# Attention and merged message stage of a four-layer graph network: h of the edge ends made by ScalarE from kept x rows with two columns, in a reordered step

## The chip, the cores and the metric

One core of a Trainium2 chip runs the whole program in one launch. The metric is the device time of that launch in microseconds (us). The engines are TensorE (PE), VectorE (DVE), ScalarE (ACT), GpSimd (POOL) and SyncE (SP, which here only issues transfers). GpSimd issues the indirect transfers (gathers and adds by index), SP nearly all others.

## What is computed

Four graph layers on 50,000 nodes of 128 values and 25,000 edges (padded to 25,088, 49 groups of 512). Each layer normalizes x per row to h = relu(layernorm(x)) and adds a layer's result to x. The first two matter here:

```python
h = jnp.maximum(_layernorm(x, axis=-1), 0.0)
x = x + _L0_gnn_ref(h, beta, edge_index)      # attention over edges and a self loop
h = jnp.maximum(_layernorm(x, axis=-1), 0.0)
x = x + _L1_gnn_ref(h, edge_index, edge_attr_4, ...)
# inside L0: alpha = exp(beta * cos(h[row], h[col]) - max), out = segment_sum(alpha * h[col]) / segment_sum(alpha)
# inside L1: messages = relu([h[src], h[dst], e] @ W1 + b1) @ W2 + b2; agg = segment_sum(messages, dst); a gated update
```

## The kernel before

The first two stages run one after the other over the 49 edge groups. P is 128 partitions, T = 4 edges of a group per partition, D = 128; the 2T = 8 rows of "edge ends" are the four sources and four targets.

`edges_attention` (names att_...) gathers the x rows of both ends (x_ends) by GpSimd's indirect loads, makes their standard deviation and its inverse (inv) and offset (off) on VectorE, h = relu(x * inv + off) on ScalarE, the weights, and the weighted rows, which TensorE sums over equal keys; GpSimd adds them to the table agg0 (rows of 130: 128 sums, the weights' sum, the count). SP stores x_ends and h of each group to the DRAM tensors ends_x and ends_h in `keep`, behind h_ready. At its start ScalarE's queue clears agg0, 13 transfers of up to 2 MB, and GpSimd's first add waits for that.

`edges_message1` (names msg_...) does, per group g, the second layer's messages, and the node sums of two groups of nodes beside them. All its engines walk through the groups in program order with semaphores between them; `e` is the parity of the group. For group g:

- SP loads the indices and keys (`index_loads`, L197 and L198), he and xe (the kept h and x of the ends, L593 and L594), then x and agg0 rows of two node groups (L573, L574), and stores node rows (L580). The index load waits for the index work of the group two back.
- GpSimd gathers the table rows of both ends (a_ends, L284) and adds the message sums of the group four back (L264), in turn, two adds then four gathers.
- TensorE: `node_sum(g-1, 0)` (p_n, L854, L855); `end_sums(g)` (p_num, L867 and L868: table rows plus w_self times he); `sum_equal(g-2)` (L240, key sums of messages, p_sum); `node_sum(g-1, 1)`; transposes of u (L901, L902); `to_messages(g-1)` (L876); p_hid (L911 to L913).
- VectorE: division of the end sums plus xe (`divide`, L625, x1e), statistics, inverse, offset, node sums, and last the index work (L211 on).
- ScalarE: `hidden(g-1)` (L759); degrees (L805, L777); the deviations (L769); u (L820, eight rows); `sums_out(g-2)` (L765, copies p_sum to out); node rows nh (L786); the flipped copies src_t and dst_t (L829, L830).

```python
                pe.wait_ge(ends_in[e], 32 * (half(k, s) + 1))
```

stands in `end_sums` before: the end sums wait for the gathers and for the two loads of kept rows.

Of the kernel before, what the change touches and what calls it, by code (L numbers as in the profile page):

```python
# [13 lines left out]
P = 128  # L14
# [281 lines left out]
def edges_attention(nc, c, x, idx_d, row_d, table, groups, targets_all, own_clears, clears, weights_in, ends_x,  # L296
                    ends_h):
# [5 lines left out]
    x_ends = sc.sb("x_ends", [P, 2, 2 * T, D])  # L303
    x_src, x_dst = x_ends[:, :, 0:T, :], x_ends[:, :, T:2 * T, :]
    x_kept, h_kept = sc.sem2("x_kept"), sc.sem2("h_kept")
# [4 lines left out]
    inv = sc.sb("inv", [P, 2, 2 * T])  # L310
    off = sc.sb("off", [P, 2, 2 * T])
# [23 lines left out]
    with nc.Block(no_gpsimd_drain=True) as block:  # L335
        @block.sync
        def _(sp):
            def keep(g, s):
                sp.wait_ge(h_ready, g + 1)
                sp.sem_inc(sc.ticks, 1)  # L340
                sp.dma_start(block_of(ends_x, g), x_ends[:, s, :, :].rearrange("p j d -> p (j d)")
                             ).then_inc(x_kept[s], 16)
                sp.dma_start(block_of(ends_h, g), h[:, s, :, :].rearrange("p j d -> p (j d)")
                             ).then_inc(h_kept[s], 16)

            def step(g, k, s):
# [12 lines left out]
            for s in range(2):  # L359
                sp.wait_ge(x_kept[s], 16 * ((groups + 1 - s) // 2))  # L360
                sp.wait_ge(h_kept[s], 16 * ((groups + 1 - s) // 2))
# [73 lines left out]
        def _(act):  # L435
# [25 lines left out]
            def step(g, k, s):  # L461
# [6 lines left out]
                if past(g, 2):  # L468
                    act.wait_ge(dot_ready, g - 1)
                    act.wait_ge(h_kept[s], 16 * k)  # L470
# [33 lines left out]
def edges_message1(nc, c, ends_x, ends_h, agg_rows, idx_d, row_d, attr_d, table, groups, targets_all, isq_src, x_v, agg_v,  # L504
# [8 lines left out]
    xe = sc.sb("xe", [P, 2, 2 * T, D])  # L513
    he = sc.sb("he", [P, 2, 2 * T, D])
# [53 lines left out]
    with nc.Block(no_gpsimd_drain=True) as block:  # L568
        @block.sync
        def _(sp):  # L570
# [11 lines left out]
            def step(g, k, s):  # L582
# [9 lines left out]
                index_loads(sp, K, g, k, e, idx_d, row_d)  # L592
                sp.dma_start(he[:, e, :, :].rearrange("p j d -> p (j d)"), block_of(ends_h, g)).then_inc(ends_in[e], 16)  # L593
# [26 lines left out]
        def _(dve):  # L620
            def divide(g, e, at):
                dve.wait_ge(num_made, 2 * g + at + 1)
                dve.wait_ge(rden_ready, g + 1)
                for j in range(T):
                    last = nc.vector.scalar_tensor_tensor(x1e[:, at * T + j, :], p_num[at][:, j, :],  # L625
                                                          rden[:, at * T + j:at * T + j + 1], xe[:, e, at * T + j, :],
                                                          ALU.mult, ALU.add)
                last.then_inc(x1e_ready, 1)
# [68 lines left out]
            def step(g, k, s):  # L697
# [17 lines left out]
                dve.wait_ge(ends_in[e], 32 * (half(k, s) + 1))  # L715
# [35 lines left out]
        def _(act):  # L751
            def attributes(g, e):
# [43 lines left out]
            def step(g, k, s):  # L796
                e = s % 2
                if past(g, 1):
                    hidden(g - 1, 1 - e)
                    if ahead(g, groups):  # L800
                        attributes(g + 1, 1 - e)
                act.wait_ge(src_in[e], 16 * T * (half(k, s) + 1))
# [20 lines left out]
                if past(g, 2):  # L823
                    sums_out(g - 2, e)
# [21 lines left out]
        def _(pe):  # L846
# [11 lines left out]
            def end_sums(g, k, s):  # L858
# [3 lines left out]
                pe.wait_ge(ends_in[e], 32 * (half(k, s) + 1))  # L862
                if past(g, 1):
                    pe.wait_ge(x1e_ready, 2 * g)
                for at in range(2):
                    rows = slice(at * T, (at + 1) * T)
                    nc.tensor.matmul(p_num[at][:, :, :], c["ident"][:, :], a_ends[:, e, rows, 0:D], start=True, stop=False)  # L867
                    nc.tensor.matmul(p_num[at][:, :, :], c["w_ident"][:, :], he[:, e, rows, :], start=False,  # L868
# [18 lines left out]
            def step(g, k, s):  # L887
# [3 lines left out]
                end_sums(g, k, s)  # L891
                if past(g, 2):
                    sum_equal(g - 2, e)
                if past(g, 1):
# [866 lines left out]
def build(nc, a):  # L1761
# [16 lines left out]
    with ctx:  # L1778
# [4 lines left out]
        ends_x, ends_h = (dram(n, (EG, P, 2 * T * D)) for n in ("ends_x", "ends_h"))  # L1783
# [40 lines left out]
        def zero_pieces(part):  # L1824
# [3 lines left out]
            for at in range(0, flat.shape[0], piece):  # L1828
# [5 lines left out]
                      for piece in zero_pieces(t)]  # L1834
# [4 lines left out]
                        loads[first:], ends_x, ends_h)  # L1839
        edges_message1(nc, c, ends_x, ends_h, agg0, a["idx"], a["dst_row"], a["attr4"], agg[0], EG, targets_dst,  # L1840
# [74 lines left out]
```

## Time and profile before

| | |
|---|---|
| median of 3 runs | 5067.45 us (5059.17 to 5071.45) |
| the profiled execution | 5047.9 us, span 5046.3 us |
| busy: PE, DVE, ACT, POOL | 3249.6, 2638.2, 2593.1, 2863.1 us |
| attention, message stage | 0 to 974 us, 974 to 2080 us |
| mean granted TensorE clock | 0.804 of full speed |

The span runs from the first to the last instruction, the execution's own time is 1.6 us longer. The rows on which the prediction rests are from this one execution. Busy shares are averages over the stage or span; the timelines show who waits for whom.

### The profile page before, as it was taken

How to read it: one execution, taken by the hardware profiler on the slowest of the kernel's cores; microseconds unless marked ns; L12 is line 12 of the kernel's file. 1: busy time of each engine (PE TensorE's matmuls, PEld its weight loads, DVE VectorE, ACT ScalarE, POOL GpSimd, SP SyncE). 2: the span in 40 equal slices, each digit the busy share in tenths (PEclk: the TensorE clock that was granted, in tenths of full speed). 3: DMA queues.
4: the chain of work that ended last, by engine and by line, in shares of the span. 5: the costliest groups of instructions: out<-in, count | busy, mean ns of one | idle time of the engine just before them, and what ended most of it. 6: DMA issues, size and time to landing. Idle time of an engine off the chain costs nothing. (4 is left out here: it accounts for less than half of the span.)

```text
span 5046.3 us, 66536 instructions
## 1 busy us (share of the span) xinstructions
PE 3249.6 (64%) x14308; PEld 2183.9 (43%) x14308; DVE 2638.2 (52%) x9367; ACT 2593.1 (51%) x6523; POOL 2863.1 (57%) x2454
## 2 busy tenths in 40 slices
PE   0222222177777777799996888888699999722222
PEld 0111111144444444455553655555477777522222
DVE  2444444267776667588885333333288888611111
ACT  3555555354444444588885433333399999500000
POOL 3777777556666666222223777777511111377777
PEclk8555555588888888899998898998899999855555
DMA  8555555556666666465653333333334444333333
GB/s 308 146 146 146 145 146 145 128 166 175 176 176 176 176 166 163 122 207 201 206 201 131 67 66 66 66 66 66 72 126 142 143 143 141 106 60 59 61 59 47
DMA packets 417100, 669.77 MB, mean 133 GB/s; under 512 B 91554, under 2 KB 195175, under 8 KB 415324
## 3 DMA queue, kind: packets, MB, share of 16 engines
q1 hardware_dynamic: 237286, 441.38, 26.5%
q0 software_dynamic: 172480, 193.43, 20.8%
q10 hardware_dynamic: 7222, 33.88, 1.7%
q14 instruction: 91, 0.75, 0.0%
q8 instruction: 21, 0.34, 0.0%
HBM read 358.61 MB, written 309.81 MB: 132 GB/s over the span
## 5 line engine op out<-in xcount | busy, mean ns | idle before, releaser
L264 POOL DMA_INDIRECT agg<-msg_out,msg_target x392 | 628.3, 1603 | 327.8 <-issue 213.1
L240 PE MATMUL att_sums<-att_val,att_same 128*128 128x130 f32 x784 | 184.4, 428 | 762.7 <-ACT att_val L451 402.8
L240 PEld LDWEIGHTS att_sums<-att_val,att_same 128*128 128x128 f32 x784 | 171.8, 331 | 775.0 <-issue 775.0
L284 POOL DMA_INDIRECT att_x_ends<-in_x,att_idx x392 | 389.2, 993 | 179.5 <-issue 108.8
L240 PE MATMUL conv_sums<-conv_x_dst,conv_same 128*128 128x128 f32 x784 | 180.5, 423 | 460.7 <-DVE conv_same L211 222.8
L284 POOL DMA_INDIRECT msg_a_ends<-agg,msg_idx x392 | 384.5, 981 | 150.8 <-issue 117.9
L1210 POOL TENSOR_TENSOR gru_inv<-gru_var,power 128x4 f32<-128x4 f32 x98 | 146.8, 1498 | 506.7 <-DVE gru_var L1247 506.7
L1441 POOL DMA_DIRECT2D out_rows<-ff_res x98 | 53.0, 541 | 631.9 <-ACT ff_xw L1605 630.2
L240 PEld LDWEIGHTS conv_sums<-conv_x_dst,conv_same 128*128 128x128 f32 x784 | 168.1, 326 | 473.1 <-issue 244.5
L264 POOL DMA_INDIRECT out_rows<-conv_out,conv_target x196 | 315.6, 1610 | 89.4 <-issue 64.9
L264 POOL DMA_INDIRECT agg<-att_out,att_target x196 | 316.1, 1613 | 86.2 <-issue 55.5
L240 PE MATMUL msg_p_sum<-msg_msg,msg_same 128*128 128x128 f32 x1568 | 232.7, 311 | 90.5 <-DVE msg_msg L1001 88.8
L240 PEld LDWEIGHTS msg_p_sum<-msg_msg,msg_same 128*128 128x128 f32 x1568 | 222.9, 223 | 150.0 <-issue 91.7
L87 DVE BATCH_NORM_STATS2 msg_stats<-msg_x_src 128x6 f32<-128x256 f32 x98 | 37.3, 422 | 474.4 <-DMA msg_x_dst<-h,msg_idx 244.6
L410 DVE BATCH_NORM_STATS2 att_stats<-att_x_ends 128x6 f32<-128x128 f32 x196 | 55.0, 281 | 439.9 <-DMA att_x_ends<-in_x,att_idx 439.9
L251 DVE TENSOR_SCALAR conv_target<-targets_src 128x4 int32 (+1 forms) x49 | 8.3, 169 | 524.2 <-DMA out_rows<-conv_out,conv_target 524.2
L1665 PE MATMUL ff_p_o<-fw,ff_hid 128*128 128x128 f32 x2352 | 278.5, 275 | 0.0
L1682 PE MATMUL ff_p_hid<-ff_u_t,fw 128*128 128x512 f32 x588 | 270.5, 596 | 2.8 <-ACT ff_u_t L1551 2.8
L1665 PEld LDWEIGHTS ff_p_o<-fw,ff_hid 128*128 128x128 f32 x2352 | 270.4, 192 | 0.0
L1052 ACT ACTIVATE msg_std<-msg_stats,ln_eps 128x8 f32<-128x8 f32 x49 | 14.9, 304 | 438.1 <-DVE msg_stats L87 438.1
L284 POOL DMA_INDIRECT msg_x_src<-h,msg_idx x196 | 192.4, 982 | 73.6 <-issue 55.5
L284 POOL DMA_INDIRECT conv_x_dst<-xw,conv_idx x196 | 195.5, 998 | 65.9 <-issue 60.0
(193 smaller groups left out, 10001.7 us busy)
## 6 DMA issues: line engine op xcount, KB each, us to landing
msg_nagg<-agg SPq DMA_DIRECT2D x98, 260.0 KB, 7.7
x<-msg_nx SPq DMA_DIRECT2D x98, 260.0 KB, 7.1
gru_x<-x SPq DMA_DIRECT2D x98, 260.0 KB, 2.8
agg<-zero SPq DMA_DIRECT2D x49, 512.0 KB
ends_x<-att_x_ends SPq DMA_DIRECT2D x49, 512.0 KB
ends_h<-att_h SPq DMA_DIRECT2D x49, 512.0 KB
msg_nx<-in_x SPq DMA_DIRECT2D x98, 256.0 KB, 6.8
msg_row<-in_dst_row SPq DMA_DIRECT2D x98, 256.0 KB, 4.2
```

The costliest lines, as they stand in the source:

```text
L87: last = nc.vector.bn_stats(stats[:, i, :], rows[:, 2 * i:2 * i + 2, :].rearrange("p t d -> p d t"))
L240: product = nc.tensor.matmul(sums[:, j, 0:columns], K.same[:, s, i, (j - first) * P:(j - first + 1) * P], rows[:, s, i, :], start=(i == fi ...
L251: nc.vector.tensor_scalar(K.target[:, s, :], targets_all[:, bass.ds(T * g, T)], 0.0, None, ALU.add).then_inc(K.target_ready, 1)
L264: pool.indirect_dma_start(table[:, :], bass.IndirectOffsetOnAxis(ap=K.target[:, s, j:j + 1], axis=0), out[:, s, j, :], None, compute_op=AL ...
L284: pool.indirect_dma_start(rows[:, s, j, :], None, source[:, :], bass.IndirectOffsetOnAxis(ap=K.idx[:, s, at + j:at + j + 1], axis=0)).then ...
L410: nc.vector.bn_stats(stats[:, s, j, :], x_src[:, s, j, :])
L1052: nc.scalar.activation(std[:, s, :], by_row(stats[:, s, :, :])[:, :, 2], ACT.Sqrt, scale=1.0 / D, bias=c["ln_eps"][:, :]).then_inc(std_rea ...
L1210: nc.gpsimd.tensor_tensor(inv[:, s % 2, :], var[:, s % 2, :], c["power"][:, 0:T], ALU.pow).then_inc(inv_ready, 1)
L1441: pool.dma_start(block_of(out_v, g), res[:, s, :, :].rearrange("p t d -> p (t d)")).then_inc(res_out[s], 16)
L1665: last = nc.tensor.matmul(p_o[s % 2][:, j, :], hid[:, s % 2, i, j * P:(j + 1) * P], c["fw2"][:, i, :], start=(i == 0), stop=(i == FC - 1))
L1682: nc.tensor.matmul(p_hid[i][:, :], c["fw1"][:, i * D:(i + 1) * D], u_t[:, s % 2, :], start=True, stop=True).then_inc(hid_made, 1)
```

## The change

In attention x_ends gets two more columns per row (X1 = 130), inv and off are written into them, and ends_x keeps rows of 130; ends_h and its store are gone, and ScalarE no longer waits for that store. In the message stage xe is loaded with its two columns, he is no longer loaded: ScalarE makes it in `end_rows`, eight instructions, in one buffer instead of two. TensorE's end sums wait for he_ready instead of the loads. `sum_equal(g-2)` moves ahead of `end_sums(g)`, `sums_out(g-2)` from behind u to ahead of `end_rows(g)`. The index loads of the first two groups move ahead of the first node loads. The rest of the program is unchanged.

```diff
-    x_ends = sc.sb("x_ends", [P, 2, 2 * T, D])
-    x_src, x_dst = x_ends[:, :, 0:T, :], x_ends[:, :, T:2 * T, :]
+    x_ends = sc.sb("x_ends", [P, 2, 2 * T, X1])
+    x_src, x_dst = x_ends[:, :, 0:T, 0:D], x_ends[:, :, T:2 * T, 0:D]
+    inv, off = x_ends[:, :, :, D], x_ends[:, :, :, D + 1]
...
-                sp.dma_start(block_of(ends_h, g), h[:, s, :, :].rearrange("p j d -> p (j d)")
-                             ).then_inc(h_kept[s], 16)
...
-                    act.wait_ge(h_kept[s], 16 * k)
...
-    xe = sc.sb("xe", [P, 2, 2 * T, D])
-    he = sc.sb("he", [P, 2, 2 * T, D])
+    xe = sc.sb("xe", [P, 2, 2 * T, X1])
+    he = sc.sb("he", [P, 2 * T, D])
+    he_ready = sc.sem("he_ready")
...
-                index_loads(sp, K, g, k, e, idx_d, row_d)
-                sp.dma_start(he[:, e, :, :].rearrange("p j d -> p (j d)"), block_of(ends_h, g)).then_inc(ends_in[e], 16)
+                if past(g, 2):
+                    index_loads(sp, K, g, k, e, idx_d, row_d)
...
+            for g in (0, 1):
+                index_loads(sp, K, g, 0, g, idx_d, row_d)
             node_loads(0, 0)
...
+            def end_rows(g, k, s):
+                e = s % 2
+                act.wait_ge(ends_in[e], 16 * (half(k, s) + 1))
+                if past(g, 1):
+                    act.wait_ge(num_made, 2 * g)
+                for j in range(2 * T):
+                    last = nc.scalar.activation(he[:, j, :], xe[:, e, j, 0:D], ACT.Relu, scale=xe[:, e, j, D:D + 1],
+                                                bias=xe[:, e, j, D + 1:D + 2])
+                last.then_inc(he_ready, 1)
...
+                if past(g, 2):
+                    sums_out(g - 2, e)
+                end_rows(g, k, s)
                 act.wait_ge(src_in[e], 16 * T * (half(k, s) + 1))
...
                 last.then_inc(u_ready, 1)
-                if past(g, 2):
-                    sums_out(g - 2, e)
                 node_rows(g, s, 0)
...
-                pe.wait_ge(ends_in[e], 32 * (half(k, s) + 1))
+                pe.wait_ge(he_ready, g + 1)
...
+                if past(g, 2):
+                    sum_equal(g - 2, e)
                 end_sums(g, k, s)
-                if past(g, 2):
-                    sum_equal(g - 2, e)
```

TensorE in the message stage, from p_hid of one group to the end sums of the next, before (p_hid is L911 to L913, the node sum L854 and L855, the end sums L867 and L868, the key sums L240):

```order
L911 MATMUL msg_p_hid<-msg_src_t,m_src 128x512
L912 MATMUL msg_p_hid<-msg_dst_t,m_dst 128x512
L913 MATMUL msg_p_hid<-msg_attr,m_attr 128x512
L854 MATMUL msg_p_n<-msg_nagg,ident 128x512
L855 MATMUL msg_p_n<-msg_nh,w_ident 128x512
L867 MATMUL msg_p_num_src<-msg_a_ends,ident 128x512
L868 MATMUL msg_p_num_src<-msg_he,w_ident 128x512
L867 MATMUL msg_p_num_dst<-msg_a_ends,ident 128x512
L868 MATMUL msg_p_num_dst<-msg_he,w_ident 128x512
L240 MATMUL msg_p_sum<-msg_msg,msg_same 128x128 x8
```

The same stretch in the changed kernel, where the lines are numbered 8 higher:

```order
L919 MATMUL msg_p_hid<-msg_src_t,m_src 128x512
L920 MATMUL msg_p_hid<-msg_dst_t,m_dst 128x512
L921 MATMUL msg_p_hid<-msg_attr,m_attr 128x512
L862 MATMUL msg_p_n<-msg_nagg,ident 128x512
L863 MATMUL msg_p_n<-msg_nh,w_ident 128x512
L240 MATMUL msg_p_sum<-msg_msg,msg_same 128x128 x8
L875 MATMUL msg_p_num_src<-msg_a_ends,ident 128x512
L876 MATMUL msg_p_num_src<-msg_he,w_ident 128x512
L875 MATMUL msg_p_num_dst<-msg_a_ends,ident 128x512
L876 MATMUL msg_p_num_dst<-msg_he,w_ident 128x512
```

The key sums stood behind the four matmuls of the end sums and now stand between the node sum and them.

ScalarE in the message stage, from hidden to the first flipped copy, before:

```order
L759 ACTIVATE msg_hid<-msg_p_hid,mb 128x512
L753 DMA msg_attr<-in_attr 4x512
L805 ACTIVATE msg_sdeg<-msg_a_ends,one 128x4
L777 ACTIVATE msg_nsdeg<-msg_nagg,one 128x4 x2
L769 ACTIVATE msg_std<-msg_stats,ln_eps 128x8
L769 ACTIVATE msg_nstd<-msg_nstats,ln_eps 128x4 x2
L820 ACTIVATE msg_u<-msg_x1e,msg_off,msg_inv 128x128 x8
L765 ACTIVATE msg_out<-msg_p_sum 128x512
L786 ACTIVATE msg_nh<-msg_nx,msg_noff,msg_ninv 128x128 x4
L829 ACTIVATE msg_src_t<-msg_p_src 128x512
```

And in the changed kernel:

```order
L766 ACTIVATE msg_hid<-msg_p_hid,mb 128x512
L760 DMA msg_attr<-in_attr 4x512
L772 ACTIVATE msg_out<-msg_p_sum 128x512
L755 ACTIVATE msg_he<-msg_xe 128x128 x8
L815 ACTIVATE msg_sdeg<-msg_a_ends,one 128x4
L784 ACTIVATE msg_nsdeg<-msg_nagg,one 128x4 x2
L776 ACTIVATE msg_std<-msg_stats,ln_eps 128x8
L776 ACTIVATE msg_nstd<-msg_nstats,ln_eps 128x4 x2
L830 ACTIVATE msg_u<-msg_x1e,msg_off,msg_inv 128x128 x8
L793 ACTIVATE msg_nh<-msg_nx,msg_noff,msg_ninv 128x128 x4
L837 ACTIVATE msg_src_t<-msg_p_src 128x512
```

msg_out has moved from behind u to behind hidden, and the eight instructions that make msg_he stand between it and the degrees.

## Rows read from the trace of the kernel before

**Rows 1.** Stages by windows: us, busy us per engine (instructions), clock, DMA share, GB/s.
```profile
0.00:974.00 974.00, 184.37 (x784) 171.76 (x784) 372.49 (x2262) 514.77 (x1669) 705.45 (x592) 0.58 0.60 163
974.00:2080.00 1106.00, 796.99 (x2662) 454.52 (x2663) 727.41 (x3138) 513.70 (x1384) 698.62 (x588) 0.84 0.61 168
```
**Rows 2.** The line L829, ScalarE's first flipped copy, over the whole span.
```profile
L829 ACT ACTIVATE msg_src_t<-msg_p_src x49: 574/597/598, 1009.2 to 2029.0; 128x512 f32<-128x512 f32 x49
```
**Rows 3.** Timeline of TensorE, a message step: start us, us, work, count, idle before.
```profile
1543.51 1.02 PE L855 MATMUL msg_p_n<-msg_nh,w_ident 128*128 128x512 f32 x2
1544.36 1.02 PE L867 MATMUL msg_p_num_src<-msg_a_ends,ident 128*128 128x512 f32 x2
...
1555.74 0.47 PE L901 MATMUL msg_p_src<-ident,msg_u 128*128 128x128 f32 x1 [4.28 <-ACT msg_u L820]
...
1559.21 1.64 PE L911 MATMUL msg_p_hid<-msg_src_t,m_src 128*128 128x512 f32 x2
...
1563.65 1.02 PE L855 MATMUL msg_p_n<-msg_nh,w_ident 128*128 128x512 f32 x2
1565.87 1.12 PE L867 MATMUL msg_p_num_src<-msg_a_ends,ident 128*128 128x512 f32 x2 [1.21 <-issue]
...
1569.40 1.95 PE L240 MATMUL msg_p_sum<-msg_msg,msg_same 128*128 128x128 f32 x16
1571.19 1.02 PE L854 MATMUL msg_p_n<-msg_nagg,ident 128*128 128x512 f32 x2
```
**Rows 4.** Timeline of ScalarE, the same step.
```profile
1538.08 0.57 ACT L829 ACTIVATE msg_src_t<-msg_p_src 128x512 f32<-128x512 f32 x1
...
1550.68 0.30 ACT L769 ACTIVATE msg_std<-msg_stats,ln_eps 128x8 f32<-128x8 f32 x1 [6.76 <-DVE msg_stats L87]
...
1552.50 3.19 ACT L820 ACTIVATE msg_u<-msg_x1e,msg_off,msg_inv 128x128 f32<-128x128 f32 x8
1555.60 0.57 ACT L765 ACTIVATE msg_out<-msg_p_sum 128x512 f32<-128x512 f32 x1
...
1557.75 0.60 ACT L829 ACTIVATE msg_src_t<-msg_p_src 128x512 f32<-128x512 f32 x1
```
**Rows 5.** Timeline of VectorE, the same step.
```profile
1548.00 1.13 DVE L625 SCALAR_TENSOR_TENSOR msg_x1e<-msg_p_num_dst,msg_rden,msg_xe 128x128 f32<-128x128 f32 x4 [0.49 <-PE msg_p_num_dst L868]
```
**Rows 6.** Timeline of TensorE, the step before.
```profile
1523.32 2.07 PE L867 MATMUL msg_p_num_src<-msg_a_ends,ident 128*128 128x512 f32 x2 [3.01 <-issue]
...
1528.27 1.95 PE L240 MATMUL msg_p_sum<-msg_msg,msg_same 128*128 128x128 f32 x16
```
**Rows 7.** One stretch of the step before, by windows.
```profile
1524.00:1526.00 2.00, 2.00 (x3) 0.67 (x2) 1.59 (x7) 0.00 (x0) 1.39 (x3) 0.50 1.15 339
```
**Rows 8.** Timeline of GpSimd and SP's queue around the index load.
```profile
1539.21 0.33 SPq L197 DMA_DIRECT2D msg_idx<-in_idx  x1
...
1542.15 1.62 POOL L264 DMA_INDIRECT agg<-msg_out,msg_target  x1 [5.83 <-issue]
```
**Rows 9.** Timeline of GpSimd in attention, one step apart.
```profile
603.32 1.72 POOL L264 DMA_INDIRECT agg<-att_out,att_target  x1 [0.30 <-issue]
...
621.50 1.63 POOL L264 DMA_INDIRECT agg<-att_out,att_target  x1 [0.30 <-issue]
```
**Rows 10.** Timeline of GpSimd and SP's queue at attention's start.
```profile
59.30 1.10 SPq L197 DMA_DIRECT2D att_idx<-in_idx  x1
...
99.96 0.67 SPq L197 DMA_DIRECT2D att_idx<-in_idx  x1
...
81.14 0.94 POOL L284 DMA_INDIRECT att_x_ends<-in_x,att_idx  x1 [37.42 <-DMA att_idx<-in_idx]
...
105.09 1.62 POOL L264 DMA_INDIRECT agg<-att_out,att_target  x1 [4.09 <-DMA att_idx<-in_idx]
```
**Rows 11.** Timeline of GpSimd and SP's queue at the message stage's start.
```profile
976.04 0.43 SPq L197 DMA_DIRECT2D msg_idx<-in_idx  x1
...
979.84 1.02 POOL L284 DMA_INDIRECT msg_a_ends<-agg,msg_idx  x1 [8.30 <-DMA msg_idx<-in_idx]
```

More of the change, by code:

```diff
@@ L293, in edge_pool, with edges_attention @@
     pool.wait_ge(added, 16 * T * groups)
-def edges_attention(nc, c, x, idx_d, row_d, table, groups, targets_all, own_clears, clears, weights_in, ends_x,
-                    ends_h):
+def edges_attention(nc, c, x, idx_d, row_d, table, groups, targets_all, own_clears, clears, weights_in, ends_x):
     sc = Scope(nc, "att")
     K = Keys(sc, "src")
-    x_ends = sc.sb("x_ends", [P, 2, 2 * T, D])
-    x_src, x_dst = x_ends[:, :, 0:T, :], x_ends[:, :, T:2 * T, :]
-    x_kept, h_kept = sc.sem2("x_kept"), sc.sem2("h_kept")
+    x_ends = sc.sb("x_ends", [P, 2, 2 * T, X1])
+    x_src, x_dst = x_ends[:, :, 0:T, 0:D], x_ends[:, :, T:2 * T, 0:D]
+    inv, off = x_ends[:, :, :, D], x_ends[:, :, :, D + 1]
+    x_kept = sc.sem2("x_kept")
     h = sc.sb("h", [P, 2, 2 * T, D])
@@ L309, in edges_attention @@
     std = sc.sb("std", [P, 2, 2 * T])
-    inv = sc.sb("inv", [P, 2, 2 * T])
-    off = sc.sb("off", [P, 2, 2 * T])
     sq = sc.sb("sq", [P, 2, 2 * T])
@@ L360, in _ @@
                 sp.wait_ge(x_kept[s], 16 * ((groups + 1 - s) // 2))
-                sp.wait_ge(h_kept[s], 16 * ((groups + 1 - s) // 2))
             for dst, src in weights_in:
@@ L501, in edges_attention, with edges_message1 @@
     sc.close()
-def edges_message1(nc, c, ends_x, ends_h, agg_rows, idx_d, row_d, attr_d, table, groups, targets_all, isq_src, x_v, agg_v,
+def edges_message1(nc, c, ends_x, agg_rows, idx_d, row_d, attr_d, table, groups, targets_all, isq_src, x_v, agg_v,
                    x1_v, isq_all):
@@ L625, in divide @@
                     last = nc.vector.scalar_tensor_tensor(x1e[:, at * T + j, :], p_num[at][:, j, :],
-                                                          rden[:, at * T + j:at * T + j + 1], xe[:, e, at * T + j, :],
+                                                          rden[:, at * T + j:at * T + j + 1], xe[:, e, at * T + j, 0:D],
                                                           ALU.mult, ALU.add)
@@ L714, in step @@
                     node_sums(g - 1, k if s else k - 1, (s - 1) % NS, 0)
-                dve.wait_ge(ends_in[e], 32 * (half(k, s) + 1))
+                dve.wait_ge(ends_in[e], 16 * (half(k, s) + 1))
                 if past(g, 1):
@@ L867, in end_sums @@
                     nc.tensor.matmul(p_num[at][:, :, :], c["ident"][:, :], a_ends[:, e, rows, 0:D], start=True, stop=False)
-                    nc.tensor.matmul(p_num[at][:, :, :], c["w_ident"][:, :], he[:, e, rows, :], start=False,
+                    nc.tensor.matmul(p_num[at][:, :, :], c["w_ident"][:, :], he[:, rows, :], start=False,
                                      stop=True).then_inc(num_made, 1)
@@ L890, in step @@
                     node_sum(g - 1, (s - 1) % NS, 0)
-                end_sums(g, k, s)
                 if past(g, 2):
                     sum_equal(g - 2, e)
+                end_sums(g, k, s)
                 if past(g, 1):
@@ L1782, in build @@
         x1, xw = dram("x1", (n_nodes, X1)), dram("xw", (n_nodes, D))
-        ends_x, ends_h = (dram(n, (EG, P, 2 * T * D)) for n in ("ends_x", "ends_h"))
+        ends_x = dram("ends_x", (EG, P, 2 * T * X1))
         xb, h2 = dram("xb", (n_nodes, D)), dram("h2", (n_nodes, D))
@@ L1838, in build @@
         edges_attention(nc, c, a["x"], a["idx"], a["src_row"], agg0, EG, targets_src, own_clears, clears[0],
-                        loads[first:], ends_x, ends_h)
-        edges_message1(nc, c, ends_x, ends_h, agg0, a["idx"], a["dst_row"], a["attr4"], agg[0], EG, targets_dst,
+                        loads[first:], ends_x)
+        edges_message1(nc, c, ends_x, agg0, a["idx"], a["dst_row"], a["attr4"], agg[0], EG, targets_dst,
                        isq_src, groups_of(a["x"], n_nodes), groups_of(agg0, n_nodes), groups_of(x1, n_nodes), isq_all)
```

## The prediction

> **What bounds the kernel now.** The change touches two stages: attention (edges_attention), the first 974 us, and the merged message stage (edges_message1), about 1106 us after it. I cut the span into stages first [rows 1]; the other stages keep their instructions. Here the reader is to see that in neither stage is an engine full: GpSimd is busy 705 of 974 us, TensorE 797 of 1106. Shares don't tell what bounds the message stage, so I read its step.
>
> A step is one group of 512 edges. Its pace is the start of the first flipped copy, L829: 49 from 1009.2 to 2029.0, so 1019.8 / 48 = 21.25 us a step on average [rows 2]. The timelines of TensorE, ScalarE and VectorE over one step show a loop that no engine leaves. From the start of the end sums (L867, L868; ES below) at 1544.36, the second division on VectorE starts at 1548.00 after waiting for TensorE [rows 3, 5], ScalarE's std at 1550.68 after waiting for VectorE, u from 1552.50 for 3.19 us [rows 4], the transposes at 1555.74 after 4.28 us of waiting for u, p_hid at 1559.21, and the node sum's second half at 1563.65, which lets the next instruction start 0.85 us later as at 1543.51 to 1544.36 [rows 3]. So the loop closes at 1564.50: 20.1 us with no outside wait. The same step by L829 is 1557.75 - 1538.08 = 19.7 us [rows 4]. I take **19.9 us for a free step**.
>
> The mean is 1.35 us above that. In longer steps TensorE waits ahead of ES, 3.01 us at 1523.32 [rows 6]: there the gathers of this step land last. They are late because GpSimd started late, 5.83 us of idle at 1542.15, its index load having been issued only at 1539.21 [rows 8]. That is a second loop, over two steps, through SP's queue and GpSimd; it ties with the first, and whichever is longer sets the step.
>
> In attention GpSimd sets the pace: an add at 603.32 has its fellow one step on at 621.50, 18.18 us, with 0.30 us between issues [rows 9]. Only its start is set by transfers: the third group's gathers begin at 81.14 after 37.42 us of waiting for an index load issued at 59.30, the first add at 105.09 after 4.09 us for one issued at 99.96 [rows 10].
>
> **The change, part by part.**
> The message step. h of the edge ends (he) is now made by eight ScalarE instructions of 128x128. TensorE's ES waits for them, all four matmuls, since the wait stands ahead of the first. On ScalarE they stand behind hidden (L759) of the group before and behind sums_out (L765), which came from its place behind u; sums_out waits for the key sums (L240), which TensorE now makes ahead of ES. Program order thus gives a strict chain: last p_hid, node sum, key sums, sums_out, eight rows, ES. Before, it was p_hid, node sum, ES. ScalarE's long idle time, 6.76 us before std [rows 4], looks like cover, but it is the time in which ES and the divisions run, and these now wait for the rows. It covers nothing.
> - Key sums on the chain: 1.95 us from start to end of its 16 passes at 1569.40 [rows 3]. Behind ES it cost nothing, being covered by the 4.28 us wait for u.
> - sums_out: 0.57 [rows 4].
> - Eight rows: the trace has no such instruction on xe, but u is eight of the same size with a scale and a bias, 3.19 us [rows 4]. Scale and bias come from a column of the row's own buffer; I price that at nothing.
> - Two handovers between engines at 0.05 us each, as u's end at 1555.69 to the transposes at 1555.74 [rows 3, 4]: 0.1.
> Together 5.8 us.
> - Given back: sums_out no longer stands between u and L829. In this step L829 was also held by the transposes, in a faster one it is not; between 0 and 0.57, I take 0.2.
> - TensorE's clock. The new idle stretch ahead of ES is 0.57 + 3.19 + 0.1 = 3.9 us in every step. After the idle 3.01 us the ES ran from 1523.32 to 1528.27, 4.95 us, against 1565.87 to 1569.40, 3.53 us, after only 1.21 us idle: 1.4 us more [rows 3, 6], at a granted 0.50 of the clock, its 1.2 GHz level [rows 7]. Bounds 0 and 1.4 per step; the new gap is longer than the one that already cost it, but not every gap meets it: I take 1.0.
> New step: 19.9 + 5.8 - 0.2 + 1.0 = **26.5 us**, 5.25 more than the mean of now. 47 steps (from group 2 on) make **+247 us**.
>
> The Trainium skill's "TensorE: Matmul & The Clock Gate", section "HAM oscillation", tells that a loop which waits for data in each turn can start each burst at the low clock. By that rule each of the 47 gaps costs the whole 1.4, so the sum would be 19 us higher; the row at 1523.32 agrees, and the row at 1565.87 shows that a short gap is free.
>
> The two-step loop doesn't add to it. Index work ends a fixed time after ES, GpSimd then needs about the 19 us of now; with 53 us for two steps instead of 42.5 the gathers land ahead of ES, and the 3.01 us waits vanish inside the new chain. sums_out also waits for the adds of two groups before its own; at a step of 26.5 us these are through many microseconds sooner. he has one buffer, freed by the ES before: long done. xe's load, issued with the index load at 1539.21, has a step to land.
>
> The load of he (512 KB a step) goes and xe grows by 8 KB: GpSimd, SP and the DMA engines have less to do, but none of them is then on the path: 0.
>
> Attention. The store of h (512 KB a group) goes. In the steady part GpSimd's issue is the pace and unchanged: 0. ScalarE's wait on it wasn't seen: 0. inv and off are written with a stride, 8 elements: 0. At the start the index load of 59.30 took until 81.14 because it stood behind both stores in SP's queue, while ScalarE's clears filled the engines. With one store of two gone that wait of 21.8 us halves, 11 us; the clears must still be complete before the first add, and the second load's 5.1 us (99.96 to 105.09) may lose half too. Bounds 2 and 14, I take **-10 us** once.
>
> Start of the message stage: the index loads now go ahead of four node loads. The first was issued at 976.04 and let the first gather start at 979.84 [rows 11]. Four issues and 1 MB less before it: bounds 0 and 5, **-3 us**.
>
> **Sum.** 247 - 13 = +234 us on the profiled execution's 5047.9 us: 5281.9. The runs' median, 5067.45, is 19.5 above that execution, so in the terms of the runs **5301 us**.
>
> **Rivals.**
> 1. Covered (faster). The gather loop, not the engines' loop, sets the step, and 0.5 MB less in the burst of loads makes gathers land sooner; ScalarE's rows fall in its idle 6.76 us. Then steps fall from 21.25 to 19.9: -65 us, -13 at the starts: 4990 us. It decides if TensorE gets to ES more than 5.8 us ahead of the gathers' landing. For: the 3.01 us at 1523.32. Against: the mean excess is 1.35 us a step, and program order puts the rows between p_hid and ES. Chance 0.04.
> 2. Only the starts gain: the rows just fill what waits there are: 5067 - 13 = 5054, or nothing at all. Chance 0.02, since it needs 5.8 us of wait in a mean step.
> 3. Half hidden (slower, less): no clock loss and a handover sooner than drawn: 24.7 us, 3.45 x 47 = 162, less 19: 5210. Chance 0.10 below 5215.
> 4. The clock stays low for most of the stage. In attention, with TensorE mostly idle, it is 0.58, here 0.84 [rows 1]. At the low level ES, key sums, node sum and p_hid (3.5 + 1.9 + 1.8 + 3.2 us, about 10) take twice their time: 9 us more a step over my 1.0, 5301 + 47 x 9 = 5720. Two waits in each step instead of one speak for it. Against: busy stretches of over 7 us remain in each step. Chance 0.04. The same page of the Trainium skill, "TensorE: Matmul & The Clock Gate", lets a loop with a wait in each turn run so; the 0.84 of now shows that one wait of 4.28 us doesn't bring it.
>
> **Numbers.** Forecast case 0.80. Low end: 24.7 us a step and the full 19 at the starts: 5210. High end: 20.1 + 5.9 + 1.4 and a second 1.4 at the transposes = 28.8 us, 7.5 x 47 = 355: 5420. I give 5215 to 5400. A measurement here tells 0.3%, 15 us: faster 0.05, same 0.02, slower 0.93.
>
> **What would show it.** Right: L829's successor (src_t) 26 to 27 us apart; TensorE idle about 4 us before ES with the rows on he as releaser; key sums directly ahead of that; ScalarE idle some 3 us between hidden and sums_out, waiting for the key sums; no wait of GpSimd's that ends the stage; attention some 10 us shorter; granted clock of the stage below 0.84. Wrong: steps under 24 us, or ES still released by gathers.

## The result, and the profile after

| | before | after |
|---|---|---|
| median (4 runs each) | 5063.31 us (5055.55 to 5071.45) | 5327.68 us (5326.72 to 5328.97) |
| the profiled execution, its span | 5047.9, 5046.3 us | 5326.95, 5325.3 us |
| granted clock, whole span | 0.804 | 0.796 |

The changed kernel is slower: ratio 1.0529, interval 1.0512 to 1.0546, +264 us by the medians. The forecast was 5301 us with a range of 5215 to 5400.

First the stages and the step, as for before. The windows of after, with the columns of [rows 1]:
```profile
0.00:966.00 966.00, 184.41 (x784) 171.82 (x784) 372.66 (x2262) 514.83 (x1669) 705.09 (x592) 0.58 0.53 138
966.00:2357.00 1391.00, 855.52 (x2662) 491.05 (x2663) 723.99 (x3138) 670.90 (x1776) 694.41 (x588) 0.80 0.44 115
```
Attention ends about 8 us sooner, the message stage runs 1391 us instead of 1106. All of the loss is there. Of work only ScalarE's rows were added: it is busy 157 us longer (49 times 3.2 us), and its share of the stage is still under a half. TensorE has the same 2662 instructions and is busy 58.5 us longer, 1.2 us a step: they run slower.

The first flipped copy of after, which answers to [rows 2]; behind the form stand the shortest, median and longest duration in ns, then the first and last start in us:
```profile
L837 ACT ACTIVATE msg_src_t<-msg_p_src x49: 597/597/597, 998.5 to 2306.1; 128x512 f32<-128x512 f32 x49
```
1307.6 / 48 = **27.24 us a step**, against 21.25. The second copy of after starts at
```profile
1022.30 0.60 ACT L837 ACTIVATE msg_src_t<-msg_p_src 128x512 f32<-128x512 f32 x1 [0.52 <-PE msg_p_dst L910]
```
so the first interval took 23.85 us (group 1 has no key sums and no sums_out yet), and the 47 behind it 27.16 to 27.60 us, 27.31 on average.

TensorE's timeline of after over one step, the answer to [rows 3]:
```profile
1499.17 2.07 PE L875 MATMUL msg_p_num_src<-msg_a_ends,ident 128*128 128x512 f32 x2 [3.92 <-ACT msg_he L755]
...
1504.30 1.02 PE L862 MATMUL msg_p_n<-msg_nagg,ident 128*128 128x512 f32 x2
...
1512.38 0.48 PE L909 MATMUL msg_p_src<-ident,msg_u 128*128 128x128 f32 x1 [6.20 <-ACT msg_u L830]
...
1515.85 1.13 PE L919 MATMUL msg_p_hid<-msg_src_t,m_src 128*128 128x512 f32 x2
...
1519.78 1.02 PE L863 MATMUL msg_p_n<-msg_nh,w_ident 128*128 128x512 f32 x2
1520.64 1.95 PE L240 MATMUL msg_p_sum<-msg_msg,msg_same 128*128 128x128 f32 x16
```
And ScalarE's timeline of after in the same step, the answer to [rows 4]:
```profile
1507.17 0.30 ACT L776 ACTIVATE msg_std<-msg_stats,ln_eps 128x8 f32<-128x8 f32 x1 [7.56 <-DVE msg_stats L87]
...
1509.14 3.18 ACT L830 ACTIVATE msg_u<-msg_x1e,msg_off,msg_inv 128x128 f32<-128x128 f32 x8 [0.28 <-DVE msg_off L633]
...
1514.38 0.60 ACT L837 ACTIVATE msg_src_t<-msg_p_src 128x512 f32<-128x512 f32 x1 [0.52 <-PE msg_p_dst L910]
...
1519.01 0.69 ACT L766 ACTIVATE msg_hid<-msg_p_hid,mb 128x512 f32<-128x512 f32 x1 [1.64 <-PE msg_p_hid L921]
...
1522.71 0.60 ACT L772 ACTIVATE msg_out<-msg_p_sum 128x512 f32<-128x512 f32 x1 [3.02 <-PE msg_p_sum L240]
1523.21 3.17 ACT L755 ACTIVATE msg_he<-msg_xe 128x128 f32<-128x128 f32 x8
```
The chain can be read across the two: node sum at 1519.78, key sums at 1520.64, ScalarE idle for 3.02 us until they are made, sums_out at 1522.71, rows of he from 1523.21, their end at 1526.38, and the end sums at 1526.51 by the next fence. Then the divisions and statistics, and ScalarE's next wait. The long idle time of ScalarE that looked like cover is still there, 7.56 us ahead of std, larger than before.

TensorE's timeline of after, the end sums one step on:
```profile
1526.51 2.07 PE L875 MATMUL msg_p_num_src<-msg_a_ends,ident 128*128 128x512 f32 x2 [3.92 <-ACT msg_he L755]
```
So end sums to end sums is 27.34 us. Cut at the same points as the free step of before [rows 3, 4]:

| stretch | before | after | difference |
|---|---|---|---|
| end sums' start to std | 6.32 | 8.00 | +1.68 |
| std to u | 1.82 | 1.97 | +0.15 |
| u to the flipped copy | 5.25 | 5.24 | 0 |
| flipped copy to the node sum's second half done | 6.75 | 6.26 | -0.49 |
| key sums, sums_out, rows, to the end sums | - | 5.87 | +5.87 |
| sum | 20.14 | 27.34 | +7.20 |

The waits of after between 1100 and 2100 us (total us, times, longest) show that this step repeats:
```profile
POOL agg L264 <- issue: 379.8, 130, 10.0
...
PE msg_p_num_src L875 <- ACT msg_he L755: 145.1, 37, 4.0
ACT msg_out L772 <- PE msg_p_sum L240: 113.5, 37, 3.1
```
37 steps, 37 waits of TensorE for the rows at 3.9 us, 37 of ScalarE for the key sums at 3.1 us. GpSimd now waits up to 10 us a step: the gather loop has slack and takes no part.

### The profile page after: what moved, and what is told of

It reads as the page before. It is cut to its first block and busy times, and to the rows that moved or that the text cites. A ratio compares the mean times of both kernels' runs of the same rounds, so it can differ in the third digit from the quotient of the medians.

```text
span 5325.3 us, 66775 instructions
## 1 busy us (share of the span) xinstructions
PE 3306.0 (62%) x14308; PEld 2219.6 (42%) x14308; DVE 2637.5 (50%) x9367; ACT 2749.3 (52%) x6915; POOL 2857.5 (54%) x2454
## 5 line engine op out<-in xcount | busy, mean ns | idle before, releaser
L240 PE MATMUL att_sums<-att_val,att_same 128*128 128x130 f32 x784 | 184.4, 429 | 756.7 <-ACT att_val L446 400.4
L240 PEld LDWEIGHTS att_sums<-att_val,att_same 128*128 128x128 f32 x784 | 171.8, 332 | 769.0 <-issue 769.0
L240 PE MATMUL conv_sums<-conv_x_dst,conv_same 128*128 128x128 f32 x784 | 180.5, 423 | 463.8 <-DVE conv_same L211 220.5
L240 PEld LDWEIGHTS conv_sums<-conv_x_dst,conv_same 128*128 128x128 f32 x784 | 168.1, 326 | 476.1 <-issue 269.4
L240 PE MATMUL msg_p_sum<-msg_msg,msg_same 128*128 128x128 f32 x1568 | 233.3, 312 | 92.2 <-DVE msg_msg L1009 90.5
L240 PEld LDWEIGHTS msg_p_sum<-msg_msg,msg_same 128*128 128x128 f32 x1568 | 223.7, 224 | 151.4 <-issue 92.5
L909 PE MATMUL msg_p_src<-ident,msg_u 128*128 128x128 f32 x196 | 85.2, 435 | 300.0 <-ACT msg_u L830 300.0
L875 PE MATMUL msg_p_num_src<-msg_a_ends,ident 128*128 128x512 f32 x98 | 100.2, 1126 | 228.5 <-ACT msg_he L755 186.6
```

Source lines behind the costliest of these rows:

```text
L240: product = nc.tensor.matmul(sums[:, j, 0:columns], K.same[:, s, i, (j - first) * P:(j - first + 1) * P], rows[:, s, i, :], start=(i == fi ...
L909: nc.tensor.transpose(p_src[:, j * P:(j + 1) * P], u[:, j, :], c["ident"][:, :])
```

## The experiments

The step of each is the time from the first to the last start of the first flipped copy, over 48, as above. Each ratio is to the kernel before on the same chip.

### Order put back, rows kept in place (old_order)

```diff
-                if past(g, 2):
-                    sums_out(g - 2, e)
                 end_rows(g, k, s)
...
                 last.then_inc(u_ready, 1)
+                if past(g, 2):
+                    sums_out(g - 2, e)
...
+                end_sums(g, k, s)
                 if past(g, 2):
                     sum_equal(g - 2, e)
-                end_sums(g, k, s)
```


> The change with its reordering undone: key sums (L240) behind the end sums on TensorE, sums_out behind u on ScalarE; the eight rows of he stay ahead of the end sums. Theory (a chain in series): ahead of the end sums stand only hidden's 0.6 us and the rows' 3.2 us from p_hid's end, against 1.8 us of node sum, so +2.0 us on a free step of 19.9 plus 0 to 1.6 of clock: 21.9 to 23.5 us a step, some 5075 to 5150 us. Rival (the rows alone cost it, the order is free): the step stays near 27.3 us, over 5280 us.

Measured: 5166.50 us (5159.54 to 5167.95), ratio 1.0217 (1.0196 to 1.0237). The flipped copy of old_order:
```profile
L837 ACT ACTIVATE msg_src_t<-msg_p_src x49: 572/577/597, 997.2 to 2144.0; 128x512 f32<-128x512 f32 x49
```
23.89 us a step: 3.35 less than after, and above the 21.9 to 23.5 us (5075 to 5150 us) that I expected. So more than half of the 6 us is the order, not the rows. TensorE's timeline of old_order, and the granted clock in the end sums (third from the end in the line of the windows):
```profile
1507.56 1.59 PE L875 MATMUL msg_p_num_src<-msg_a_ends,ident 128*128 128x512 f32 x2 [2.05 <-ACT msg_he L755]
...
1512.79 1.95 PE L240 MATMUL msg_p_sum<-msg_msg,msg_same 128*128 128x128 f32 x16
```
```profile
1508.00:1510.00 2.00, 2.00 (x4) 0.87 (x3) 0.00 (x0) 0.00 (x1) 1.70 (x2) 0.52 1.12 326
```
The end sums wait 2.05 us for the rows and take 5.23 us to the next instruction, against 3.53 after a short gap before [rows 3]. 20.14 + 2.05 + 1.7 = 23.9 us: the whole step is explained by the free step, the rest of the rows that stands behind the node sum, and the low clock after it.

### Rows ahead of sums_out, key sums left where the change put them (rows_first)

```diff
+                end_rows(g, k, s)
                 if past(g, 2):
                     sums_out(g - 2, e)
-                end_rows(g, k, s)
```


> The change with sums_out behind the eight rows instead of ahead of them on ScalarE; the key sums stay ahead of the end sums on TensorE. Theory: rows (3.2 us behind hidden) and node sum plus key sums (3.6 us) run side by side, the end sums start about 2.4 us later than in the old kernel and TensorE hardly idles ahead of them, so no clock is lost there: 22.3 us a step, 5090 us, at or below the kernel with the old order. Rival (clock plays no part): slower than the old order by 0.4 us a step, 20 us.

Measured: 5089.28 us (5085.87 to 5091.99), ratio 1.0061 (1.0040 to 1.0081). The flipped copy of rows_first:
```profile
L837 ACT ACTIVATE msg_src_t<-msg_p_src x49: 597/597/599, 999.4 to 2071.1; 128x512 f32<-128x512 f32 x49
```
22.33 us a step, as expected, and 238 us less than after by the medians, for two calls swapped on ScalarE. The key sums now run while the rows are made, and fill TensorE's gap. TensorE's timeline of rows_first:
```profile
1499.98 1.12 PE L875 MATMUL msg_p_num_src<-msg_a_ends,ident 128*128 128x512 f32 x2 [0.24 <-ACT msg_he L755]
...
1502.66 1.02 PE L876 MATMUL msg_p_num_dst<-msg_he,w_ident 128*128 128x512 f32 x2
```
The end sums wait 0.24 us and run at full speed. Against old_order the end sums stand behind 1.8 us more of TensorE's work, and yet the step is 1.56 us shorter. Two things differ there: the wait is 1.8 us shorter, which the key sums take up again, and the clock, which is left as the gain.

### The gap filled with work of no use (filled_gap)

```diff
-                pe.wait_ge(he_ready, g + 1)
                 if past(g, 1):
                     pe.wait_ge(x1e_ready, 2 * g)
+                for at in (0, 1, 0, 1):
+                    nc.tensor.matmul(p_num[at][:, :, :], c["ident"][:, :], a_ends[:, e, at * T:(at + 1) * T, 0:D],
+                                     start=True, stop=True)
+                pe.wait_ge(he_ready, g + 1)
```


> The change with four more matmuls of 128x512 ahead of TensorE's wait for he, into the end sums' own PSUM, which the end sums then overwrite; nothing else moves. Theory: the 3.92 us of idle time ahead of the end sums costs 1.6 us of clock in each step; filled for 3.4 us, the end sums take 3.5 instead of 5.1 us: 25.7 us a step, 5250 us. Rival (the clock has no part in it, the step is the sum of its waits): 27.3 us, 5328 us, or more where the fill is longer than the wait.

Measured: 5272.21 us (5266.36 to 5272.97), ratio 1.0425 (1.0404 to 1.0446). The flipped copy of filled_gap:
```profile
L837 ACT ACTIVATE msg_src_t<-msg_p_src x49: 597/597/598, 1001.1 to 2246.1; 128x512 f32<-128x512 f32 x49
```
25.94 us a step, 1.30 less than after, though TensorE does four matmuls more; I had expected 25.7 us and 5250. TensorE's timeline of filled_gap over one step:
```profile
1491.32 1.91 PE L887 MATMUL msg_p_msg<-m,msg_hid 128*128 128x128 f32 x8
1493.03 1.82 PE L922 MATMUL msg_p_hid<-msg_src_t,m_src 128*128 128x512 f32 x2
...
1504.30 1.13 PE L878 MATMUL msg_p_num_src<-msg_a_ends,ident 128*128 128x512 f32 x2 [0.41 <-ACT msg_he L755]
...
1507.84 1.02 PE L862 MATMUL msg_p_n<-msg_nagg,ident 128*128 128x512 f32 x2
...
1517.54 1.52 PE L887 MATMUL msg_p_msg<-m,msg_hid 128*128 128x128 f32 x8
...
1519.21 1.10 PE L922 MATMUL msg_p_hid<-msg_src_t,m_src 128*128 128x512 f32 x2 [0.15 <-issue]
```
The windows of filled_gap have the end sums at the full clock, 1.00, where those of after had 0.50:
```profile
1506.00:1508.00 2.00, 2.00 (x6) 0.92 (x5) 1.13 (x4) 0.00 (x0) 1.70 (x2) 1.00 0.36 33
```
The end sums take 3.54 us, against 5.13 in after: 1.6 us back, though they still start only when the rows are made, after a last wait of 0.41 us. So it is the clock that made them long. Part of the gain is lost again in some steps, in which p_msg and p_hid after the wait for u take 1.91 and 1.82 us instead of 1.52 and 1.10. That is why the mean gains 1.3.

### Rows one group ahead, old order (a_group_ahead)

```diff
-                if past(g, 2):
-                    sums_out(g - 2, e)
-                end_rows(g, k, s)
...
                     node_degrees(g, k, s, i)
+                if ahead(g, groups):
+                    end_rows(g + 1, half(k, s) + s % 2, 1 - e)
```
he has two buffers here, sums_out and the key sums stand where they stood before.

> The rows of he are made one group ahead, behind the degrees, in ScalarE's idle time before std, with two buffers; key sums and sums_out in the old order. Theory: the rows leave the chain ahead of the end sums and fit in the 6.8 us of idle; the step falls to the free 19.9 us or, where gathers land late, to at most the 21.25 of before: 5000 to 5060 us, at or below the kernel before. Rival (xe lands too late for the early rows, so they delay std): 22 us a step or more, over 5095 us.

Measured: 5003.40 us (5000.52 to 5011.81), ratio 0.9896 (0.9873 to 0.9918): 1% faster than before, and faster than after. The flipped copy of a_group_ahead:
```profile
L837 ACT ACTIVATE msg_src_t<-msg_p_src x49: 577/597/598, 999.2 to 1985.2; 128x512 f32<-128x512 f32 x49
```
20.54 us a step. ScalarE's timeline of a_group_ahead:
```profile
1521.58 3.19 ACT L754 ACTIVATE msg_he<-msg_xe 128x128 f32<-128x128 f32 x8 [1.06 <-DMA msg_xe<-ends_x]
...
1527.29 0.30 ACT L775 ACTIVATE msg_std<-msg_stats,ln_eps 128x8 f32<-128x8 f32 x1 [2.52 <-DVE msg_stats L87]
```
and TensorE's:
```profile
1520.97 1.02 PE L876 MATMUL msg_p_num_src<-msg_a_ends,ident 128*128 128x512 f32 x2
```
The same eight instructions now lie in ScalarE's idle time while the end sums of this group run. Even after a late load they are followed by 2.52 us of waiting, and end sums to std is 6.32 us as before. The cover was there, one group further on; the data for it is there too, for all but 1.06 us in the step shown. The gain over before, 55 us by the medians, is about what the two parts below are worth without any rows, 42 us for the bytes (no_h_load) and 11 at the starts.

### Half of the rows (half_rows)

```diff
-                for j in range(2 * T):
+                for j in range(2 * T if isinstance(g, int) and g == 0 else T):
```
The kernel leaves out four of the eight rows: those of the targets are made in the first group alone and used in all.

> The change with only four of the eight rows of he made in each group (those of the targets are made in the first group alone, so its output isn't the reference's). Theory (the rows are in series): 4 x 0.39 = 1.6 us a step less, and a wait ahead of the end sums of 2.4 instead of 3.9 us, which may give some clock back: 24.5 to 25.7 us a step, 5195 to 5255 us. Rival (key sums and sums_out alone set the start of the end sums, the rows lie beside them): no change from 5328 us.

Measured: 5220.08 us (5218.11 to 5221.01), ratio 1.0328 (1.0308 to 1.0348). The flipped copy of half_rows:
```profile
L837 ACT ACTIVATE msg_src_t<-msg_p_src x49: 597/597/598, 998.0 to 2199.9; 128x512 f32<-128x512 f32 x49
```
25.04 us a step, 2.20 less than after for 1.55 us less of rows. That fits rows which count in full, with the remaining 0.65 from the clock: with 2.38 us of waiting ahead of them the end sums take 5.2 us in every third step and 3.53 us in the two others. TensorE's timeline of half_rows shows one of each:
```profile
1486.25 1.91 PE L875 MATMUL msg_p_num_dst<-msg_a_ends,ident 128*128 128x512 f32 x2
...
1510.60 1.12 PE L875 MATMUL msg_p_num_src<-msg_a_ends,ident 128*128 128x512 f32 x2 [2.38 <-ACT msg_he L755]
```

### The load of h taken from the kernel before (no_h_load)

The edit is to the kernel before. It leaves out the loads of he from the third group on; he keeps the rows of the first two groups.

```diff
-                sp.dma_start(he[:, e, :, :].rearrange("p j d -> p (j d)"), block_of(ends_h, g)).then_inc(ends_in[e], 16)
+                if isinstance(g, int) and g < 2:
+                    sp.dma_start(he[:, e, :, :].rearrange("p j d -> p (j d)"), block_of(ends_h, g)
+                                 ).then_inc(he_in[e], 16)
...
-                dve.wait_ge(ends_in[e], 32 * (half(k, s) + 1))
+                dve.wait_ge(ends_in[e], 16 * (half(k, s) + 1))
...
-                pe.wait_ge(ends_in[e], 32 * (half(k, s) + 1))
+                pe.wait_ge(ends_in[e], 16 * (half(k, s) + 1))
+                pe.wait_ge(he_in[e], 16)
```


> The kernel before with he loaded for the first two groups only and then used again (so its output isn't the reference's); no rows are made on ScalarE, no order changes. It shows what 512 KB less in each burst of loads is worth by itself. Theory: the gathers land sooner, the waits ahead of the end sums shrink, the step falls from 21.25 towards the free 19.9 to 20.5 us: -35 to -60 us, about 5010 us, like the kernel that makes the rows a group ahead. Rival (the late gathers come from GpSimd's and the index loads' order, not from the bytes): 21.2 us a step, 5058 us.

Measured: 5016.18 us (5013.04 to 5023.08), ratio 0.9929 (0.9908 to 0.9949). The flipped copy of no_h_load:
```profile
L832 ACT ACTIVATE msg_src_t<-msg_p_src x49: 580/597/598, 1011.2 to 1993.4; 128x512 f32<-128x512 f32 x49
```
20.46 us a step, 0.8 less than before. The load's bytes are worth 42 us in before, if nothing is paid for them. What gives way are the waits for gathers. The waits of before between 1100 and 1800 us:
```profile
DVE msg_den L707 <- DMA msg_a_ends<-agg,msg_idx: 69.0, 16, 6.2
```
The same of no_h_load:
```profile
DVE msg_den L710 <- DMA msg_a_ends<-agg,msg_idx: 34.9, 17, 3.5
```
TensorE now goes into the end sums without a wait in nearly every step, and the steps settle at 20.4 to 20.6 us, not at 19.9. From the flipped copy to the end sums they take about 7.0 us, where the two steps of before in [rows 3, 4] took 6.28 and 6.75. p_hid starts at the low clock there. TensorE's timeline of no_h_load (1.92 us, against 1.64 in [rows 3]):
```profile
1544.00 1.92 PE L915 MATMUL msg_p_hid<-msg_src_t,m_src 128*128 128x512 f32 x2
```
a_group_ahead, which has no such wait either, steps at the same pace.

### The store of h kept in attention (h_stored_still)

```diff
+                sp.dma_start(block_of(ends_h, g), h[:, s, :, :].rearrange("p j d -> p (j d)")
+                             ).then_inc(h_kept[s], 16)
...
+                    act.wait_ge(h_kept[s], 16 * k)
```


> The change with h of the edge ends still stored (512 KB a group) though nothing loads it, and ScalarE waiting for that store as before. Theory: only attention's start feels it: the first add goes back from 100.9 to about 105 us, steady steps stay at 18.2 us: +4 to +8 us on 5328, within what can be told. Rival (the store also slows the steady part): +20 us or more.

Measured: 5335.47 us (5332.81 to 5339.17), ratio 1.0559 (1.0539 to 1.0580). That is 7.8 us above after by the medians, of two different chips; the intervals of the two ratios overlap, so the traces have to tell it. The step was as after's, 27.23 us. GpSimd's timeline of after has the first add at
```profile
100.92 1.62 POOL L264 DMA_INDIRECT agg<-att_out,att_target  x1 [4.18 <-DMA att_idx<-in_idx]
```
and that of h_stored_still at
```profile
104.36 1.62 POOL L264 DMA_INDIRECT agg<-att_out,att_target  x1 [3.68 <-DMA att_idx<-in_idx]
```
Attention's last add starts at 962.22 in after and at 969.84 in h_stored_still. So its whole gain from the store is 7.6 us, of which 3.4 lie ahead of the first add.

### Only the index loads moved (index_first)

The edit is to the kernel before.

```diff
-                index_loads(sp, K, g, k, e, idx_d, row_d)
+                if past(g, 2):
+                    index_loads(sp, K, g, k, e, idx_d, row_d)
...
+            for g in (0, 1):
+                index_loads(sp, K, g, 0, g, idx_d, row_d)
             node_loads(0, 0)
```


> The kernel before with one thing from the change: the index loads of the first two groups go ahead of the first node loads in the message stage. Theory: the first gather starts 3.6 us sooner after the stage's start, nothing else moves: 5055 us, no difference that can be told in the whole, 3 to 4 us in the profile. Rival (it opens the two-step loop further, so that steps shorten): 10 us or more.

Measured: 5051.87 us (5047.03 to 5057.80, 10 runs) beside 5057.93 (13 runs), ratio 0.9994 (0.9983 to 1.0005): not told from no change by the times. The trace tells it. GpSimd's timeline of index_first at the stage's start:
```profile
976.16 1.01 POOL L284 DMA_INDIRECT msg_a_ends<-agg,msg_idx  x1 [4.80 <-DMA msg_idx<-in_idx]
```
3.7 us sooner than in [rows 11]. The gather's wait for the index load fell from 8.30 to 4.80 us, 3.5 us. The steps were as before's.

### Statistics of nodes ahead of the divisions (moments_early)

On top of a_group_ahead, an attempt at a faster version. On ScalarE the two nstd of the node groups move ahead of std with them, which the cut does not show.

```diff
                 nc.vector.reciprocal(rden[:, :], den[:, :]).then_inc(rden_ready, 1)
+                for i in range(2):
+                    node_moments(g, k, s, i)
...
                 pair_stats(nc, stats[:, :, :], x1e[:, :, :], 2 * T).then_inc(stats_ready, 1)
-                for i in range(2):
-                    node_moments(g, k, s, i)
```


> The kernel that makes the rows a group ahead, with the node groups' statistics (node_moments and ScalarE's two nstd) moved ahead of the divisions, into VectorE's idle time there. They are 1.5 us of VectorE between the ends' statistics and u, on the engines' loop. Theory (two loops that tie): the engines' loop falls by some 1.5 us to about 19 us, and then the gather loop (GpSimd's 19.1 us of issue a step and the late index load) holds the step at 19.3 to 20.0 us: 4940 to 4985 us. Rival (the engines' loop alone sets the step): 19.0 us or less, below 4935 us. Rival (the gather loop already sets it): no change from 20.5 us, 5003 us.

Measured: 5005.72 us (5003.83 to 5013.32), ratio 0.9919 (0.9901 to 0.9937). No gain over a_group_ahead: a miss, and the rival's case. The flipped copy of moments_early:
```profile
L837 ACT ACTIVATE msg_src_t<-msg_p_src x49: 574/597/597, 996.6 to 1989.1; 128x512 f32<-128x512 f32 x49
```
20.68 us a step, but single steps run from 18.1 to 25.1, where those of a_group_ahead lie between 19.4 and 21.2. Short steps did come: std to u fell from 1.83 to 0.78 us in all. They alternate with long ones that wait for gathers. GpSimd's and VectorE's timeline of moments_early:
```profile
1519.06 1.62 POOL L264 DMA_INDIRECT agg<-msg_out,msg_target  x1 [5.09 <-issue]
...
1541.93 0.23 DVE L704 TENSOR_SCALAR msg_den<-msg_a_ends,w_self 128x8 f32<-128x8 f32 x1 [2.78 <-DMA msg_a_ends<-agg,msg_idx]
```
The waits of a_group_ahead between 1100 and 2000 us have
```profile
DVE msg_den L704 <- DMA msg_a_ends<-agg,msg_idx: 44.7, 23, 3.3
```
and those of moments_early
```profile
DVE msg_den L704 <- DMA msg_a_ends<-agg,msg_idx: 92.1, 22, 5.6
```
VectorE's waits for gathers double. With the engines' loop this short the gather loop over two steps, about 41 us, holds the mean; that is read from the waits. In the late steps two more things eat the gain: the statistics of the nodes, now behind a late gather and ahead of the divisions, push std back (end sums to std 7.2 us instead of 6.4), and in 8 of 46 steps the end sums meet the low clock again. Which part of the gather loop (index load, GpSimd's issues, the landing) would have to give was not tried.

## Why the prediction held, step by step, and where it was off

- **What bounds the step: right.** The loop of end sums, divisions, std, u, flipped copy, p_hid and node sum closes in after as in before, and the new chain stands between node sum and end sums. I took 19.9 us from two measures, 20.1 and 19.7. The stretch-by-stretch table goes with the first, 20.14, and old_order and rows_first come out right with it, so 0.24 of the miss is here. The two measures differ only in how fast p_hid ran, 1.64 us or 1.20 at its start, and neither is where a step without waits settles: no_h_load and a_group_ahead give 20.5 us. Rival 1's floor of 19.9 was too low by the same 0.6 us.
- **The chain of 5.8 us: right.** 5.87 measured, from the key sums' start to the end sums': 1.95 + 0.12 + 0.50 + 3.17 + 0.13, the handovers being 0.12 and 0.13 where I had 0.05 each. Eight rows with scale and bias in the row's own buffer took 3.17 us, as u's 3.18: nothing for the column. Half_rows confirms that rows count one to one, rows_first that it is the order of sums_out and rows which puts the key sums and sums_out on the path.
- **Given back 0.2: wrong, it is 0.** The flipped copy was held by the transposes, 0.52 us in each of the steps of after, and u to the flipped copy is 5.24 us against 5.25. sums_out had been covered by the transposes all along.
- **The clock, 1.0 a step: mis-sized, and the largest part of the miss.** Every gap met it, not seven in ten. The end sums took 5.13 us in after, 1.60 more than the 3.53 of [rows 3], above my upper bound of 1.4, which came from a 3.01 us gap [rows 6]; against the free step's own 3.44 us it is 1.69. Std to u lost another 0.15 in the step shown, while p_hid ran 0.5 faster than in the step of before (1.13 against 1.64 us). Net +1.68 + 0.15 - 0.49 - 0.01 = 1.33, 0.33 more than forecast. The trace of before already spoke against both the bound and the seven in ten: from its third group on, every one of the nine steps in which TensorE waited 2.38 us or longer ahead of the end sums paid, seven of them 1.4 to 1.7 us and two of them 2.8 and 2.9. One of these two, in TensorE's timeline of before:
```profile
1202.92 2.07 PE L867 MATMUL msg_p_num_src<-msg_a_ends,ident 128*128 128x512 f32 x2 [3.34 <-DMA msg_a_ends<-agg,msg_idx]
```
  Its end sums ran until 1209.34, 6.42 us. The windows of after (clock third from the end of the row) have the end sums at the 1.2 GHz level:
```profile
1500.00:1502.00 2.00, 2.00 (x4) 0.78 (x3) 0.00 (x0) 0.00 (x0) 1.62 (x1) 0.50 0.15 33
```
  By the rule of the Trainium skill's "TensorE: Matmul & The Clock Gate", section "HAM oscillation", that I had set beside this term, each gap costs the whole price, which gave 19 us more, 5320; the trace of after agrees with it, end sums of 5.1 us in each step from group 2 on, and 5327.68 measured. half_rows, where gaps of 2.38 us cost in one step of three, does not.
- **Steps: +247 forecast, +288 measured** between first and last flipped copy. The count of 47 was right. The step shown is 27.34 against 26.5, the 0.84 made of 0.24 + 0.07 + 0.2 + 0.33 above; over the 47 steps the mean is 27.31, which makes 38 us. The other 3 us are the first interval, 23.85 us instead of 21.25, which the forecast left as it was though the rows stand in it too.
- **Bytes at 0: right here, and only here.** no_h_load shows that half a megabyte less is worth 0.8 us a step where the gather loop ties with the engines'. In after the engines' loop is 6 us longer, GpSimd waits 10 us a step, and the gain is out of reach; that is read from the waits, no run put the load back into after. Rival 1 was right in its mechanism for gathers and wrong in its cover for the rows. Rival 2 needed a wait of 5.8 us ahead of the end sums in a mean step; before has 0.9.
- **Attention's start, -10: mis-sized, too large.** The first add came at 100.92 instead of 105.09, 4.2 us. SP's and GpSimd's timeline of after, the answer to [rows 10]:
```profile
57.96 1.09 SPq L197 DMA_DIRECT2D att_idx<-in_idx  x1
...
74.67 0.94 POOL L284 DMA_INDIRECT att_x_ends<-in_x,att_idx  x1 [31.01 <-DMA att_idx<-in_idx]
```
  From issue to gather 16.7 us instead of 21.8: one store of two gone took a quarter of the wait, not half, and the second index wait stayed at 4.18 us (4.09 before). From there to the last add, 969.99 in before and 962.22 in after, another 3.6 us went. Of these 1.5 came little by little in the steady part, which I had put at 0 (the add of 902.37 is that of 896.68 in after), and 2.1 in the last groups. That these 2.1 are the last stores, which no longer hold the end, I only argue. Together 7.8 us, and h_stored_still shows that the store accounts for 7.6.
- **Message start, -3: right.** 3.5 us in index_first alone, and in after the gather's wait is 4.90 us against 8.30 [rows 11].
- **Rival 4, the clock low through the stage: fell.** The windows of after give 0.80 for the stage, 0.84 before, and p_hid, the node sum and the key sums take no longer than in the step of before (1.13 against 1.64 us, 1.02 against 1.02, 1.95 against 1.95). **Rival 3, half hidden:** old_order is what it would have looked like, and it needs the old order of the key sums and sums_out.

Sum in the profiled execution: 5281.9 forecast, 5326.95 measured. The miss of 45 us is 41 in the steps (38 and 3, above), 2 net at the starts and 2 elsewhere. Single terms missed both ways: 0.2 given back that wasn't, a clock term too small, a start too large. That the total stayed in the range rests on the mechanism and the chain of 5.8 us.

## What to carry to other kernels

In a loop of engines in program order, read the idle time of an engine by what must be done before it ends: 7 us of idle ahead of std was no cover for work that the end sums need first, but it is cover for the next group's. When a piece of work goes onto an engine's queue, put it ahead of whatever in the queue waits for another engine (two lines swapped were worth 238 us here), and where it makes a gap on TensorE, look for work of TensorE's that can stand in that gap. Price removed traffic only together with the loop that it would shorten: the same bytes were worth 42 us with the engines' loop free, and by the waits nothing behind a longer one.

## What the runs showed of the hardware

- The low clock fell at the same place in every step: from the second interval on, after's steps lie between 27.16 and 27.60 us and old_order's between 23.76 and 24.07, where those of before, some of which wait for gathers, lie between 19.2 and 26.7.
- A wait of 2.05 us (old_order) cost the end sums 1.7 us in the step shown, one of 3.92 us (after) cost 1.6, and one of 2.38 us (half_rows) cost something in some steps and nothing in others. In moments_early a gap of 3.11 us cost nothing: TensorE's timeline has
```profile
1626.94 1.12 PE L876 MATMUL msg_p_num_src<-msg_a_ends,ident 128*128 128x512 f32 x2 [3.11 <-DMA msg_a_ends<-agg,msg_idx]
```
  and the end sums took 3.53 us. So in these kernels the length of the gap alone does not tell the price. What TensorE did before it differs too, and this was not separated.
- Matmuls of no use in a gap made the kernel faster, 25.94 against 27.24 us a step.
